# Causal mask of the transposed self-attention scores: mask products on TensorE replaced by selects on GpSimd

## The chip, the cores and the metric

The kernel runs on one core of one Trainium2 chip. The metric is the device time of one execution in microseconds (us), the median of several runs. Engines are named as the profile does: PE is TensorE (PEld its weight loads), DVE is VectorE, ACT is ScalarE, POOL is GpSimd, SP is the queue that starts most transfers.

## What is computed

One decoder layer, post-norm: causal self-attention, cross-attention to a context, and a block with grouped-query attention, a gate and top-1 experts. Each is added to its input and normed. Batch 2, 256 tokens, width 128. The change touches self-attention alone:

```python
# x (2, 256, 128), 16 heads of 8
h = x @ W1 + b1
q, k, v = (h[..., :d], h[..., d:2 * d], h[..., 2 * d:])      # per head
w = jnp.einsum('bhqd,bhkd->bhqk', q, k) / dk
mask = jnp.tril(jnp.ones((S, S), dtype=x.dtype))
w = jax.nn.softmax(w * mask - (1.0 - mask) * NEG_BIG, axis=-1)
a = jnp.einsum('bhqk,bhkd->bhqd', w, v)
a = jnp.swapaxes(a, 1, 2).reshape(B, S, E)
return a @ Wp + bp
```

## The kernel before

**Layout.** Everything is laid out by hand: buffers at fixed offsets, one instruction list per engine, semaphores between them. On each engine instructions run in the order in which they are written, so a wait holds up all that stands behind it. Three stages follow each other: the opening (self-attention, interleaved with the projection of the context to keys and values for the cross-attention), the cross-attention (32 steps over batch and heads), and the last block.

**Self-attention in two passes.** The heads stand in stacks, four in the four row groups of 32 partitions each, each with 32 rows of split parts of q or k. The first pass (`pe_scores`, L480) puts queries on the partitions; VectorE takes the maximum of each row (`dve_max`, L638) and writes it, split in two, into the spare rows of the query stack. After another transpose (`pe_maxrows`, L431; copies at L600 on ScalarE and L605 on VectorE), the second pass (`pe_scoresT`) makes the transposed scores with the row maximum already subtracted, keys on the partitions and queries along the free dimension. So exponentials can be taken straight from PSUM, and their result is the moving operand of the value products. Sums of the exponentials come from a column of ones in the padded values.

**Rounds.** Each pass has six rounds, `(b, kind)` for two batches and three kinds. Kind 0 is the batch's short tile (128 by 128 for each of 16 heads, four per bank); kinds 1 and 2 are the long tile of the first 128 keys against 256 queries, half of the heads each. A round fills four banks, 0 to 3, in two halves of two banks (1024 columns). In the transposed pass the first 128 columns of each block are the diagonal block, where part of the entries lie above the diagonal. Before, each bank starts with a mask product (L504): the identity as weights, `low` (0 or -2^100) spread over the blocks, start=True, and the scores (L513) are added to it with start=False. In rounds 0 to 2 the halves are made one after the other, so that the first can be read sooner; in rounds 3 to 5 the four banks are made together.

**The order around it.** ScalarE takes the exponential of a half (`act_exp`, L616, 1024 columns) into one of three buffers `a.pt[r % 3]`, counted in `s_E`. Round 3 reuses round 0's buffer and waits for both value products of batch 0 (`s_PV`). The value products (`pe_values`, L583) of a batch are two groups of 32: the first needs the rounds of kinds 0 and 1, the second kind 2 as well. Between rounds stand the key chunks of the context (`k_chunk`, three products of 512 columns at L680 to L682, banks 6 and 7), which ScalarE copies as a high part (L1379) and VectorE as the low part (L1829). Each chunk after the first two waits for the low part two before it (`s_kdn`). After the value products come a copy (L1837), transposes back (L594), the norm (L654, L656), a transpose and the output projection (L776, copy at L1392, L783), the residual sum (L1862) and layer norm statistics on VectorE, their root on ScalarE (L1293, L1294), and transposes of the normed rows (L791), from which the cross-attention's queries and latent keys are made. TensorE's order is:

```python
pe_scoresT(pe, a1, 0)
k_chunks(2)
pe_scoresT(pe, a1, 1)
k_chunks(2)
pe_scoresT(pe, a1, 2)
pe_values(pe, a1, 0, 0)
k_chunks(2)
pe_scoresT(pe, a1, 3)
pe_values(pe, a1, 0, 1)
k_chunks(2)
pe_scoresT(pe, a1, 4)
pe_untranspose(pe, a1, 0)
k_chunks(2)
```

then the transposes and projection of batch 0, one key chunk, round 5, `pe_values(1, 0)`, one key chunk, `pe_values(1, 1)`, the transposes of the layer norm, and so on. ScalarE's order is two exponentials of a round, two key copies, and so on; round 5's exponentials follow batch 0's first layer norm root.

**GpSimd.** In the opening it writes constants and zeros (L289 to L305), copies split parts (L318, L320) and makes the low part of the value and key weights (L310). Its next work is the normalizing of the cross-attention's probabilities (L358). `s_po` counts its own chain: one memset, four copies, and much later one more memset. The last block has a self-attention of its own (`a2`), whose passes are other functions; only `pe_values` is shared by both.

Of the kernel before, what the change touches and what calls it, by code (L numbers as in the profile page):

```python
# [17 lines left out]
ALU = mybir.AluOpType  # L18
X = mybir.AxisListType.X

P = 128
# [3 lines left out]
B, S, D, SC = 2, 256, 128, 512  # L25
# [20 lines left out]
def decoder_layer(nc, d_a, d_x, d_ctx, d_cols, d_wkv, d_wq, d_wout, d_g, d_we1, d_we2, d_be, d_out):  # L46
    ctx = ExitStack()
    with ctx:
        def sem(name):
            return ctx.enter_context(nc.semaphore(name))  # L50


        base = 16512
# [56 lines left out]
        ps = ctx.enter_context(nc.psum_tensor("ps", [P, 8, 512], F))  # L110
# [4 lines left out]
        idR = cR[:, 0:P]  # L115
        up = cR[:, P:2 * P]
        low = cR[:, 2 * P:3 * P]

        def attn_buffers(tag, o_qst, o_kst, o_vp, o_pt, o_ots, o_otok, o_ott, o_qs, o_ks, o_h, kgroups):
            a = Attn()  # L120
            a.s_qsplit, a.s_ksplit = sem(tag + "q_split"), sem(tag + "k_split")
            a.s_T, a.s_q_ev, a.s_k_ev = sem(tag + "transposed"), sem(tag + "q_ready"), sem(tag + "k_ready")
            a.s_vp = sem(tag + "v_padded")
            a.s_S, a.s_max, a.s_nm = sem(tag + "scores"), sem(tag + "max_taken"), sem(tag + "negmax_split")
            a.s_q2T, a.s_q2a, a.s_q2d = (sem(tag + n) for n in (
                "q_with_max_T", "q_with_max_ready_act", "q_with_max_ready_dve"))
            a.s_ST, a.s_E, a.s_PV = sem(tag + "scores_t"), sem(tag + "exp_done"), sem(tag + "pv_done")
            a.s_ots, a.s_OT, a.s_O = sem(tag + "o_copied"), sem(tag + "o_untransposed"), sem(tag + "o_normed")
            a.kg = kgroups
            a.qst = at(tag + "qst", 4 * 512, R, o_qst)  # L130


            a.kst = at(tag + "kst", 2048, R, o_kst)
            a.vh = 4 * kgroups
            a.vp = at(tag + "vpad", NT * a.vh * 32, F, o_vp)
            a.pt = [at(f"{tag}pt{i}", 2048, F, o_pt[i]) for i in range(3)]
            a.ots = at(tag + "ots", 1024, F, o_ots)
            a.otok = at(tag + "otok", NT * P, F, o_otok)
            a.ott = at(tag + "ott", NT * P, F, o_ott)
            a.qs = at(tag + "qs", NT * 512, F, o_qs)  # L140
            a.ks = at(tag + "ks", NT * kgroups * P, F, o_ks)
            a.h = at(tag + "h", NT * (P + 64 * kgroups), F, o_h)
            return a

        LAT = o_klh
        a1 = attn_buffers("sa_", LAT + 24 * KB, LAT + 32 * KB, LAT + 40 * KB,
                          [LAT, LAT + 8 * KB, LAT + 16 * KB], o_ot + 4 * KB,
                          o_q, o_q + 2 * KB, LAT, LAT + 8 * KB, LAT + 16 * KB, 4)
# [47 lines left out]
        s_dv, s_ac, s_po = sem("dve_chain"), sem("act_chain"), sem("pool_chain")  # L196
# [56 lines left out]
        def v_bank_before(n):  # L253

            return max((m for m in range(n) if V_BANKS[m] == V_BANKS[n]), default=None)

        block = ctx.enter_context(nc.Block())


# [26 lines left out]
        def _(pool):  # L286
            def max_slots(a):
# [8 lines left out]
                               base=0, pattern=[[-1, P]], channel_multiplier=1).then_inc(s_const, 1)  # L296

            pool.affine_select(out=cS[:, 0:P], in_=cS[:, 0:P], compare_op=ALU.is_ge, fill=NEG,
                               base=0, pattern=[[-1, P]], channel_multiplier=1).then_inc(s_const, 1)
            pool.affine_select(out=cS[:, P:2 * P], in_=cS[:, P:2 * P], compare_op=ALU.is_ge, fill=NEG,  # L300
                               base=0, pattern=[[1, P]], channel_multiplier=-1).then_inc(s_const, 1)
# [5 lines left out]
            def kv_low(s_hi, c0, s_lo):  # L307
                w = slice(c0, c0 + 1024)
                pool.wait_ge(s_hi, 1)
                pool.tensor_tensor(wkvl[:, w], wkv[:, w], wkvh[:, w].bitcast(F), ALU.subtract).then_inc(s_lo, 1)  # L310
# [15 lines left out]
            pool.wait_ge(s_cTl, 2)  # L326
            kv_low(s_khi, 0, s_klo)

            rope = wG[:, G_ROPE:G_ROPE + 32].rearrange("p (t k d) -> p t k d", t=2, k=2)
            ks2 = a2.ks[:, :].rearrange("p (t n r d) -> p t n r d", t=NT, n=4, r=4)  # L330

# [20 lines left out]
            def x_norm(s, u, s_done):  # L352

                slot = (2 * s + u) % 4
                p = pr[:, slot * 768:slot * 768 + 768]
                k = x_col(s, u)
                pool.wait_ge(s_rc, s + 1)
                pool.tensor_tensor(p, p, rc[:, k:k + 1].to_broadcast([P, KT * P]), ALU.mult).then_inc(s_done, 1)  # L358
# [23 lines left out]
            for s in range(1, NS):  # L382
                x_norm(s - 1, 0, s_n0)
                x_norm(s - 1, 1, s_n1)
                if s % 2 == 0 and s <= 2 * NP:
                    q_low(s // 2 - 1)
                if s == 20:
                    pool.wait_ge(s_pv, 16)
                    max_slots(a2)
                if s == 21:  # L390
                    pool.memset(a2.vp[:, :], 0.0).then_inc(s_po, 1)
                    pool.wait_ge(s_po, 6)
                    pool.memset(a2.vp[:, :].rearrange("p (n c) -> p n c", c=32)[:, :, HD:HD + 1],
                                1.0).then_inc(s_zero, 1)
                if s in (26, 27):
                    f_swapped(0, (s - 26,))
# [26 lines left out]

        ROUNDS = [(b, kind) for b in range(B) for kind in range(3)]

        def q_transposes(pe, a, b, bk, s_done):
            for g in range(4):
# [23 lines left out]
        def free_scoresT(a, r, hf):  # L453

            if r % 3 == 0 and (r == 0 or a is a2):
                return a.s_max, (11 if a is a1 else 5 + 2 * r) + hf
            return a.s_E, 2 * (r - 1) + hf + 1

        def pe_scores(pe, a, r):

            b, kind = ROUNDS[r]
            if r % 3 == 0:
# [27 lines left out]
        def pe_scoresT(pe, a, r):  # L490

            b, kind = ROUNDS[r]
            if kind == 0:
                pe.wait_ge(a.s_q2a, b + 1)
                pe.wait_ge(a.s_q2d, b + 1)
            tok = 256 * b
            n = 4 if kind == 0 else 2
            w = 512 // n
            q1 = tok + (P if kind == 0 else 0)
            for quads in ((0, 1), (2, 3)) if r < 3 else ((0, 1, 2, 3),):  # L500
                for j in quads:
                    if j % 2 == 0:
                        pe.wait_ge(*free_scoresT(a, r, j // 2))
                    pe.matmul(ps[:, j, :].rearrange("p (n w) -> p n w", n=n)[:, :, 0:P], idR,  # L504
                              low.unsqueeze(1).to_broadcast([P, n, P]), start=True, stop=False,
                              skip_group_check=True)
                for m in range(n):
                    g = m if kind == 0 else 2 * (kind - 1) + m
                    k0 = 512 * g + tok + (P if kind == 0 else 0)
                    q0 = 512 * g + q1  # L510
                    for j in quads:
                        s = slice(32 * j, 32 * j + 32)
                        last = pe.matmul(ps[:, j, w * m:w * m + w], a.kst[s, k0:k0 + P], a.qst[s, q0:q0 + w],  # L513
                                         start=False, stop=True, skip_group_check=True)
                        if m == n - 1 and j % 2 == 1:
                            last.then_inc(a.s_ST, 1)

        def pe_scores_shared(pe, a, r):


            b, kind = ROUNDS[r]
            if kind == 0:
# [22 lines left out]
        def pe_scoresT_shared(pe, a, r):  # L545

            b, kind = ROUNDS[r]
            if kind == 0:
# [18 lines left out]

        def pe_values(pe, a, b, half):

            pe.wait_ge(a.s_E, 2 * (3 * b + 2 + half))  # L570
            if half == 0:
                pe.wait_ge(a.s_vp, b + 1 if a is a2 else 1)
                if b > 0:
                    pe.wait_ge(a.s_O, 2 * b)
            short = a.pt[(3 * b) % 3]
            long = a.pt[(3 * b + 1 + half) % 3]
            for m in range(2):
                g = 2 * half + m
                for t, (buf, c0, w) in enumerate(((long, 256 * m, 256), (short, P * g, P))):
                    for j in range(4):  # L580
                        head = (4 * g + j) if a.kg > 1 else j
                        v0 = ((2 * b + t) * a.vh + head) * 32
                        last = pe.matmul(ps[32 * j:32 * j + 32, 4 + half, 256 * m + 256 - w:256 * m + 256],  # L583
                                         a.vp[:, v0:v0 + 32], buf[:, 512 * j + c0:512 * j + c0 + w],
                                         start=(t == 0), stop=(t == 1), skip_group_check=True)
            last.then_inc(a.s_PV, 1)
# [33 lines left out]
        def dve_max(dve, a, r, v, need):  # L620

            b, kind = ROUNDS[r]
            t = 2 * b + (0 if kind == 0 else 1)
# [53 lines left out]
        def _(pe):  # L677
# [74 lines left out]
            def k_chunks(m):  # L752
                nonlocal kn
                for _ in range(m):
                    k_chunk(kn)
                    kn += 1
# [4 lines that stand above are left out]
# [1560 lines left out]
```

## Time and profile before

| | us |
|---|---|
| median of 3 runs | 344.09 |
| lowest and highest | 342.13 and 344.87 |
| the profiled execution | 342.16 |
| its span, first to last instruction | 340.4 |
| PE busy | 299.7 (88%) |
| DVE busy | 237.4 (70%) |
| ACT busy | 197.3 (58%) |
| POOL busy | 148.6 (44%) |

A span is the time between the first and the last instruction in one profiled execution; the execution's own time is a little longer. Busy time of TensorE is modelled, since its products overlap: a record starts before the one ahead of it has ended, so records add up to more than the time they fill. The chain of waits doesn't have this overlap. Times of GpSimd's records are rough; the spacing of their starts is better.

### The profile page before, as it was taken

To read this page: it belongs to the slowest core of one execution; us is meant where nothing else is said; L and a number is where in the kernel's file an instruction comes from. 1 tells how busy PE (TensorE), PEld (TensorE's weight loads), DVE (VectorE), ACT (ScalarE), POOL (GpSimd) and SP (SyncE) were. 2 spreads that over 40 slices of the span, in tenths; PEclk is the share of its full clock that TensorE was granted. 3 is DMA by queue.
4 is the path that set the end of the run, shared out by engine and by line. 5 is a ranking of instruction groups with operands and counts; after the bars stand their busy time and mean duration, and the time that the engine had idled before them with its cause. 6 is when DMAs were issued, how large, how long until landed. Compare 5 with 4: busy or idle time off the path is not lost.

```text
span 340.4 us, 7710 instructions
## 1 busy us (share of the span) xinstructions
PE 299.7 (88%) x3082; PEld 236.8 (70%) x3082; DVE 237.4 (70%) x436; ACT 197.3 (58%) x441; POOL 148.6 (44%) x138
## 2 busy tenths in 40 slices
PE   8789999998989999999999998975686779988981
PEld 5667676675678889888988887853455556665761
DVE  5957633788868888888588789448448463775746
ACT  2756685767567787777488789232731842155130
POOL 5501100000059998998587787088390034006200
PEclk9959999999999999999999999999999999979997
DMA  7300000000000000055000000000000000000000
GB/s 271 161 2 0 1 3 2 0 2 0 2 0 2 3 4 2 4 216 225 4 2 2 2 2 3 2 2 3 0 2 0 0 2 0 2 0 0 0 18 16
DMA packets 1924, 8.17 MB, mean 24 GB/s; under 512 B 344, under 2 KB 600, under 8 KB 1632
## 3 DMA queue, kind: packets, MB, share of 16 engines
q1 hardware_dynamic: 1600, 7.14, 5.4%
q8 instruction: 25, 0.41, 0.5%
q10 hardware_dynamic: 288, 0.53, 0.5%
q14 instruction: 11, 0.09, 0.1%
HBM read 7.41 MB, written 0.26 MB: 23 GB/s over the span
## 4 chain that ended last, share of the span: by engine, by line
PE 68%; DVE 15%; ACT 9%; issue 3%; DMA 2%; POOL 2%; POOLq 1%; SPq 0%; DVEq 0%; ACTq 0%
PE ps L999 13%; PE ps L895 9%; PE ps L882 7%; DVE stats L638 4%; PE ps L884 4%; PE ps L680 4%; PE ps L583 3%; ACT ga_pt L616 3%; PE ps L682 3%; PE ps L681 3%; PE ps L1187 2%; PE ps L1141 2%; DMA ctx_tok<-d_ctx 2%; PE ps L1019 2%; PE ps L431 2%
## 5 line engine op out<-in xcount | busy, mean ns | idle before, releaser
L358 POOL TENSOR_TENSOR probs<-probs,rc 128x768 f32<-128x768 f32 x62 | 89.6, 1467 | 79.4 <-DVE rc L1948 79.4
L1933 DVE TENSOR_REDUCE negmax<-ps 128x1 f32<-128x768 f32 x64 | 59.0, 954 | 17.0 <-PE ps L884 16.8
L1466 ACT ACTIVATE probs<-ps,negmax 128x768 f32<-128x768 f32 x64 | 57.2, 898 | 19.8 <-DVE negmax L1933 19.6
L895 PE MATMUL ps<-ident,probs 64*128 64x64 f32 x768 | 58.6, 225 | 0.9 <-DVE probsT L1942 0.9
L895 PEld LDWEIGHTS ps<-ident,probs 64*128 64x128 f32 x768 | 53.0, 138 | 3.7 <-issue 1.3
L1942 DVE COPY probsT<-ps 128x512 f32<-128x512 f32 x56 | 36.1, 681 | 3.8 <-PE ps L895 3.8
L999 PE MATMUL ps<-probsT,vc 128*64 128x128 f32 x512 | 35.0, 279 | 0.5 <-ACT ot L1498 0.5
L638 DVE TENSOR_REDUCE stats<-ps 128x4 f32<-128x1024 f32 (+1 forms) x24 | 28.2, 1217 | 9.5 <-PE ps L480 6.4
L412 POOL TENSOR_TENSOR xm_lo<-mask_rows,h2T_lo 128x512 fp32r<-128x512 f32 x8 | 14.0, 1757 | 47.0 <-ACT mask_rows L1612 47.0
L882 PE MATMUL ps<-kc_hi,q_hi 64*128 64x512 f32 x64 | 31.2, 488 | 1.3 <-ACT probs L1466 1.3
L999 PEld LDWEIGHTS ps<-probsT,vc 128*64 128x64 f32 x512 | 27.3, 136 | 5.5 <-issue 1.8
L882 PE MATMUL ps<-kc_hi,q_lo 64*128 64x512 f32 x64 | 25.3, 395 | 0.0
L882 PE MATMUL ps<-kc_lo,q_hi 64*128 64x512 f32 x64 | 25.1, 392 | 0.0
L1477 ACT ACTIVATE probsT<-ps 128x512 f32<-128x512 f32 x32 | 19.1, 598 | 3.4 <-PE ps L895 2.5
L999 PE MATMUL ps<-probsT,vl 128*64 128x128 f32 x256 | 19.4, 273 | 0.0
L884 PE MATMUL ps<-kl_hi,q_hi 64*128 64x256 f32 x64 | 19.1, 298 | 0.0
L1829 DVE TENSOR_TENSOR kc_lo<-ps,kc_hi 128x512 fp32r<-128x512 f32 x16 | 10.7, 685 | 10.2 <-ACT kc_hi L1379 10.2
L884 PE MATMUL ps<-kl_hi,q_lo 64*128 64x256 f32 x64 | 17.7, 277 | 0.0
L884 PE MATMUL ps<-kl_lo,q_hi 64*128 64x256 f32 x64 | 17.7, 276 | 0.0
L882 PEld LDWEIGHTS ps<-kc_hi,q_hi 64*128 64x128 f32 x64 | 12.0, 187 | 7.3 <-ACT probs L1466 4.6
L1141 PE MATMUL ps<-w_hi,xm_hi 128*128 128x512 f32 x32 | 13.5, 422 | 3.8 <-POOL xm_lo L412 3.0
L999 PEld LDWEIGHTS ps<-probsT,vl 128*64 128x64 f32 x256 | 15.1, 137 | 0.0
(279 smaller groups left out, 747.9 us busy)
## 6 DMA issues: line engine op xcount, KB each, us to landing
w_raw<-d_we SPq DMA_DIRECT2D x1, 2048.0 KB, 7.8
w_raw<-d_we SPq DMA_DIRECT2D x1, 1024.0 KB, 10.9
wA<-d_a SPq DMA_DIRECT2D x1, 768.0 KB, 4.7
wG<-d_g SPq DMA_DIRECT2D x1, 556.0 KB, 11.8
ctx_tok<-d_ctx SPq DMA_DIRECT2D x1, 512.0 KB, 6.8
wkv_raw<-d_wkv ACTq DMA_DIRECT2D x1, 512.0 KB, 7.2
wkv_raw<-d_wkv SPq DMA_DIRECT2D x1, 512.0 KB, 7.9
xq_w<-d_wq SPq DMA_DIRECT2D x1, 512.0 KB, 8.5
```

The costliest lines, as they stand in the source:

```text
L358: pool.tensor_tensor(p, p, rc[:, k:k + 1].to_broadcast([P, KT * P]), ALU.mult).then_inc(s_done, 1)
L412: pool.tensor_tensor(xml[b][:, 512 * j:512 * j + 512].rearrange("p (e t) -> p e t", e=2), mkB[:, 512 * (j % 2):512 * (j % 2) + 512].rearra ...
L638: dve.tensor_reduce(dst, src, X, ALU.max, negate=True).then_inc(a.s_max, 1)
L882: return pe.matmul(bank(2 * hh), qq, kk, start=(m < 2), stop=(m > 3))
L884: return pe.matmul(bank(2 * hh + 1, 0, S), qq, kk, start=(m < 2), stop=(m > 3))
L895: return pe.transpose(out, pr[rows, (slot * KT + kt) * P:(slot * KT + kt + 1) * P], ident[rows, rows])
L999: last = pe.matmul(ps[64 * hh:64 * hh + 64, x_bank(s), 0:P].rearrange("p (h c) -> p h c", h=2), v, p, start=(kt == 0), stop=(kt == KT - 1))
L1141: pe.matmul(bank(t), xmh[b][:, xx], w1h[:, ww], start=(e == 0), stop=False)
L1466: A.activation(pr[:, slot * 768:slot * 768 + 768], ps[:, 2 * u:2 * u + 2, :].rearrange("p a b -> p (a b)")[:, 0:768], ACT.Exp, bias=negmax ...
L1477: A.activation(pT[:, p0:p0 + 512], bank(6), ACT.Copy).then_inc(s_cpA, 1)
L1933: V.tensor_reduce(negmax[:, k:k + 1], ps[:, 2 * u:2 * u + 2, :].rearrange("p a b -> p (a b)")[:, 0:768], X, ALU.max, negate=True).then_inc ...
L1942: V.tensor_copy(pT[:, p0:p0 + 512], bank(bk)).then_inc(s_cpD, 1)
```

## The change

In self-attention's transposed pass the 24 mask products go, and the score products start their banks themselves (start=True). The exponentials above the diagonal are then whatever the scores give. GpSimd, after the weights' low parts, gets twelve selects, one for each half of a round: `sa_causal(r, hf)` waits for the exponential and overwrites with 0, in place, each entry of the diagonal blocks whose query is before its key. `blocks` is 8 for kind 0 (1024 elements a partition) and 4 for the others (512). Each select counts in `s_po`, which stands at 5 before them and at 17 after. `pe_values` of `a1` waits for the selects where it waited for the exponentials; `a2` is as it was. A later wait on `s_po` goes from 6 to 18. The waits for free banks stay on `s_E`. `ROUNDS` moves up in the file.

```diff
@@ -254,6 +254,8 @@
 
             return max((m for m in range(n) if V_BANKS[m] == V_BANKS[n]), default=None)
 
+        ROUNDS = [(b, kind) for b in range(B) for kind in range(3)]
+
         block = ctx.enter_context(nc.Block())
 
 
@@ -326,6 +328,18 @@
             pool.wait_ge(s_cTl, 2)
             kv_low(s_khi, 0, s_klo)
 
+            def sa_causal(r, hf):
+
+                blocks = 8 if ROUNDS[r][1] == 0 else 4
+                p = a1.pt[r % 3][:, 1024 * hf:1024 * hf + 1024].rearrange("p (n w) -> p n w", n=blocks)[:, :, 0:P]
+                pool.wait_ge(a1.s_E, 2 * r + hf + 1)
+                pool.affine_select(out=p, in_=p, compare_op=ALU.is_ge, fill=0.0, base=0,
+                                   pattern=[[0, blocks], [1, P]], channel_multiplier=-1).then_inc(s_po, 1)
+
+            for r in range(len(ROUNDS)):
+                sa_causal(r, 0)
+                sa_causal(r, 1)
+
             rope = wG[:, G_ROPE:G_ROPE + 32].rearrange("p (t k d) -> p t k d", t=2, k=2)
             ks2 = a2.ks[:, :].rearrange("p (t n r d) -> p t n r d", t=NT, n=4, r=4)
 
@@ -389,7 +403,7 @@
                     max_slots(a2)
                 if s == 21:
                     pool.memset(a2.vp[:, :], 0.0).then_inc(s_po, 1)
-                    pool.wait_ge(s_po, 6)
+                    pool.wait_ge(s_po, 18)
                     pool.memset(a2.vp[:, :].rearrange("p (n c) -> p n c", c=32)[:, :, HD:HD + 1],
                                 1.0).then_inc(s_zero, 1)
                 if s in (26, 27):
@@ -423,7 +437,6 @@
 
 
 
-        ROUNDS = [(b, kind) for b in range(B) for kind in range(3)]
 
         def q_transposes(pe, a, b, bk, s_done):
             for g in range(4):
@@ -498,12 +511,8 @@
             w = 512 // n
             q1 = tok + (P if kind == 0 else 0)
             for quads in ((0, 1), (2, 3)) if r < 3 else ((0, 1, 2, 3),):
-                for j in quads:
-                    if j % 2 == 0:
-                        pe.wait_ge(*free_scoresT(a, r, j // 2))
-                    pe.matmul(ps[:, j, :].rearrange("p (n w) -> p n w", n=n)[:, :, 0:P], idR,
-                              low.unsqueeze(1).to_broadcast([P, n, P]), start=True, stop=False,
-                              skip_group_check=True)
+                for j in quads[::2]:
+                    pe.wait_ge(*free_scoresT(a, r, j // 2))
                 for m in range(n):
                     g = m if kind == 0 else 2 * (kind - 1) + m
                     k0 = 512 * g + tok + (P if kind == 0 else 0)
@@ -511,7 +520,7 @@
                     for j in quads:
                         s = slice(32 * j, 32 * j + 32)
                         last = pe.matmul(ps[:, j, w * m:w * m + w], a.kst[s, k0:k0 + P], a.qst[s, q0:q0 + w],
-                                         start=False, stop=True, skip_group_check=True)
+                                         start=True, stop=True, skip_group_check=True)
                         if m == n - 1 and j % 2 == 1:
                             last.then_inc(a.s_ST, 1)
 
@@ -567,7 +576,10 @@
 
         def pe_values(pe, a, b, half):
 
-            pe.wait_ge(a.s_E, 2 * (3 * b + 2 + half))
+            if a is a1:
+                pe.wait_ge(s_po, 5 + 2 * (3 * b + 2 + half))
+            else:
+                pe.wait_ge(a.s_E, 2 * (3 * b + 2 + half))
             if half == 0:
                 pe.wait_ge(a.s_vp, b + 1 if a is a2 else 1)
                 if b > 0:
```

## Rows read from the trace of the kernel before

**Rows 1.** The page, part 1: busy time by engine, share of span.

```profile
PE 299.7 (88%) x3082; PEld 236.8 (70%) x3082; DVE 237.4 (70%) x436; ACT 197.3 (58%) x441; POOL 148.6 (44%) x138
```

**Rows 2.** Table of stretches: length, busy time (instructions) by engine, clock, DMA share, GB/s.

```profile
40.00:56.70 16.70, 16.70 (x163) 12.18 (x164) 6.63 (x10) 10.49 (x14) 0.00 (x0) 1.00 0.01 2
56.70:69.20 12.50, 11.52 (x121) 8.42 (x122) 8.75 (x25) 10.12 (x17) 0.00 (x0) 1.00 0.00 1
```

**Rows 3.** Groups by line, 39.9 to 69.2 us: busy, mean ns; idle before.

```profile
L504 PE MATMUL ps<-const_r 128*128 128x256 f32 (+1 forms) x24 | 5.9, 339 | 0.2 <-ACT sa_pt L616 0.2
```

**Rows 4.** Chain of waits, 38 to 96 us: start, length, what.

```profile
41.91 0.66 PE ps L504 x2
42.57 0.59 PE ps L513 x8
...
46.00 0.23 PE ps L504 x2
...
46.66 0.43 PE ps L504 x2
47.10 0.43 PE ps L513 x3
...
50.64 1.44 PE ps L583 x32
...
53.67 0.93 PE ps L504 x4
...
56.71 1.95 ACT sa_pt L616 x2
...
58.70 0.50 PE ps L504 x2
...
59.71 1.92 ACT sa_pt L616 x2
...
64.44 0.48 PE ps L504 x4
...
67.69 1.47 PE ps L583 x32
```

**Rows 5.** Timeline of ScalarE: start, length, what [idle before].

```profile
43.28 2.20 ACT L616 ACTIVATE sa_pt<-ps 128x1024 f32<-128x1024 f32 x2 [0.74 <-PE ps L513]
...
46.71 1.94 ACT L616 ACTIVATE sa_pt<-ps 128x1024 f32<-128x1024 f32 x2
...
58.53 1.09 ACT L1379 ACTIVATE kc_hi<-ps 128x512 fp32r<-128x512 f32 x2
...
65.59 1.92 ACT L616 ACTIVATE sa_pt<-ps 128x1024 f32<-128x1024 f32 x2
```

**Rows 6.** Timeline of GpSimd, from the first instruction.

```profile
1.68 0.29 POOL L298 TENSOR_SCALAR_AFFINE_SELECT const_f<-const_f 128x128 f32<-128x128 f32 x1
1.92 0.29 POOL L300 TENSOR_SCALAR_AFFINE_SELECT const_f<-const_f 128x128 f32<-128x128 f32 x1
...
3.08 1.80 POOL L303 MEMSET sa_vpad<- 128x2048 f32 x1
...
8.49 0.65 POOL L318 COPY sa_qs<-sa_qs 128x256 f32<-128x256 f32 x1 [3.25 <-ACT sa_qs L1308]
...
10.40 0.40 POOL L318 COPY sa_qs<-sa_qs 128x256 f32<-128x256 f32 x1 [0.72 <-ACT sa_qs L1308]
...
11.84 2.39 POOL L310 TENSOR_TENSOR wkv_lo<-wkv_raw,wkv_hi 128x1024 fp32r<-128x1024 f32 x1 [0.70 <-DVE sa_ks L1784]
```

**Rows 7.** Timeline of VectorE: the first low parts of key chunks.

```profile
46.00 1.36 DVE L1829 TENSOR_TENSOR kc_lo<-ps,kc_hi 128x512 fp32r<-128x512 f32 x2 [2.76 <-ACT kc_hi L1379]
```

**Rows 8.** Table of stretches of 1 us where the clock fell and rose.

```profile
15.00:16.00 1.00, 0.01 (x1) 0.01 (x1) 1.00 (x2) 0.94 (x3) 0.00 (x0) 1.00 0.00 0
...
18.00:19.00 1.00, 0.64 (x10) 0.30 (x8) 1.00 (x8) 0.39 (x2) 0.00 (x0) 0.76 0.00 0
...
25.00:26.00 1.00, 1.00 (x7) 0.72 (x4) 0.77 (x1) 0.77 (x3) 0.00 (x0) 0.83 0.00 0
```

## Prediction

> **What bounds the kernel now.** I read the page first, then the stretch in which the edit lies, engine by engine, then the chain of waits, and last GpSimd from its first instruction. The page says that TensorE is busy 88% of the span [rows 1]. The edited passes lie between 41.9 and 69.2 us. In the table of stretches TensorE has no idle time from 40.0 to 56.7 and 11.52 us of work in the next 12.5, at a granted clock of 1.00, while GpSimd does nothing in either [rows 2]. Grouped by line, the 24 mask products (L504) show 5.9 us, but these records overlap [rows 3]. The chain gives each piece without overlap [rows 4]: it runs over TensorE until 56.71, then over two exponentials, the masks and scores of round 4, two more exponentials, and on through the layer norm. So nearly all mask products lie on it. But ScalarE sits close behind: its exponentials of rounds 0 and 1 start at 43.28 and 46.71, and between them it does nothing but two copies of key chunks (1.23 us, from 45.48 to 46.71) [rows 5]. A saving on TensorE can become a wait for ScalarE there. That is why I follow the order through the four engines and don't just add up TensorE's time.
>
> **What goes.** Round 0 has two mask pairs of 0.66 each (the second is as long as the first). Round 1 has 0.23 and 0.43; the larger one includes the return from 32-row scores to a full-height product. Round 2 repeats this. Round 3 loses 0.93, round 4 the 0.50 behind its exponentials, round 5 0.48 [rows 4]. The sum is 1.32 + 0.66 + 0.66 + 0.93 + 0.50 + 0.48 = 4.55 us. This is the bound from above, if TensorE alone set the pace.
>
> **What comes.** Twelve selects on GpSimd. Those of rounds 0 and 3 touch 1024 elements a partition, the other eight 512. The trace has this operation at 128 elements only: two of them start at 1.68 and 1.92, 0.24 apart, and last 0.29 [rows 6]. From below: at the rate of the memset, 1.80 for 2048 or 0.88 ns an element, a select takes 0.90 for 1024 and 0.45 for 512. From above: with two inputs a tensor-tensor takes 2.39 for 1024, so 1.2 for 512; eight small selects, 1.9 to 2.3, are under that. The quick copy takes 0.40 for 256, or 1.6 ns an element with its fixed part. A select has one input as the copy has, and the fixed part in its small record is not paid eight times, so I take 1.3 for 1024 and 0.7 for 512. GpSimd's own work costs nothing: it is empty from here to the cross-attention. What counts is the wait of the value products, which now goes to the selects. Behind it in TensorE's order stand the next key chunks, scores and transposes, from which ScalarE and VectorE copy.
>
> The first copy of 256 took 0.65, the later one 0.40 [rows 6], so a neighbour can hold up a select by 0.25. The Trainium skill (page "SBUF — State Buffer", section "SBUF: two separate sides") says that GpSimd shares a port pair with VectorE and that whoever holds it makes the other wait for the whole instruction. The longer copy agrees with that. By it the last select could wait for a VectorE operation of the layer norm, and the gain worked out below would be some 0.3 smaller. The sum goes by the rows alone.
>
> **Following the order.** All times are of the profiled execution.
> (a) Round 0. TensorE leaves the transposes at 41.91. The first half's scores take 0.59 [rows 4] and are there at 42.5, not 43.16. ScalarE has just made its copy of the queries then, so the first exponential starts at 42.6 in place of 43.28: 0.68 earlier. ScalarE keeps its own pace from there: round 1's exponentials end at 47.95, not 48.65 [rows 5].
> (b) TensorE has round 0's scores at 43.1, two key chunks (1.59, as from 52.08 to 53.67) at 44.7 and round 1's scores (twice 0.43) at 45.55 [rows 4]. Key chunk 2 needs VectorE's first low part, which started at 46.00 and takes 0.68 [rows 7]. TensorE came for chunk 2 at 47.53, with 0.85 to spare; now the low part is there at 46.0 and TensorE waits 0.5. Two chunks and round 2's scores bring it to 48.5.
> (c) The first value products need round 1's last select. GpSimd takes round 0 from 43.65 to 46.2, keeps up with round 1 and ends 0.7 behind its last exponential: 48.65. The products start there, not at 50.64 [rows 4]: 2.0 earlier. Of the 2.64 us that TensorE no longer needs up to here, 0.65 has become waiting.
> (d) From there to the end of the second value products there is only TensorE's work: 1.44, two chunks 1.59, round 3's scores and the products 2.08 (54.60 to 56.68). It was 50.64 to 56.68, now it is 0.93 less, from 48.65 to 53.75. Round 2's select (51.15 + 0.7 = 51.85) is done before 52.3, when it is wanted. The gain is 2.9.
> (e) Round 3's exponentials wait for these products, as before, and carry the 2.9. Round 4's scores would be another 0.50 sooner, but ScalarE has two key copies to make first: it was free for round 4 at 59.62 [rows 5], and the chain has its start at 59.71 [rows 4]. Only 0.1 of the 0.5 counts, and I take none. Round 5's exponentials follow projection and layer norm, so they run from 62.7 to 64.6 instead of 65.59 to 67.51 [rows 5]. The 0.48 of round 5 counts for nothing either.
> (f) The last value products started at 67.69 [rows 4], 0.18 after the exponentials. TensorE is now ready for them at 67.69 - 2.9 - 0.48 = 64.3, but the last select ends at 64.6 + 0.7 = 65.3. With a hop they start at 65.35, and the gain falls from 2.9 to 2.3. All later work hangs on this: the transposes of the layer norm, the copies, the projections.
>
> The sum: 4.55 removed, less 0.65 in (c), 0.5 and 0.48 in (e) and 0.6 in (f), leaves 2.3. The execution profiled took 342.16 us, 340.4 of it the span: so 339.9. The three runs shown have a median of 344.09, from 342.13 to 344.87, and the profiled one stands at their low end. A run like it would be at 339.9, one like the median at 341.8. I forecast between them, 341.0.
>
> With the selects at the lower price (0.90, 0.45) the gain is 2.6: 339.5. With 2.0 and 1.0, round 0's selects end at 47.65 and round 1's at 49.65, the first values gain 0.95, the second 1.87, and the last select ends 1.0 behind the last exponential and its line of two: a gain of 0.9, 341.2.
>
> **Rivals.**
> *The select costs what a two-input operation costs* (2.4 and 1.2). Then GpSimd is the slowest engine of the opening: round 0 until 48.45, round 1 until 50.85, first values at 50.9, 0.26 later than before. The 0.93 of round 3 makes it 0.67 sooner. Round 5's two selects stand in line and end 2.4 behind its first exponential: the last values start at 68.35 against 67.69. Slower by 0.65: 342.8. It decides from about 2.25 us for 1024. For it: the engine's slowest row. Against: one input only, and a small select of 0.29. Chance 0.12.
> *TensorE sets the pace after all*, and all it loses is won: 4.55, 337.6. Chance 0.06, since ScalarE stands close behind in rounds 0, 1 and 4.
> *The gain is lost further on.* Past 69 us VectorE and ScalarE alternate on the chain, and an order that fits the old times may wait elsewhere. No change, 342.2. Chance 0.13; I find no such wait in the order, as every engine's work there follows the last value products.
> *The clock falls.* TensorE was idle from 15 to 16 us and for parts of the next three; its granted clock fell to its lower level (1.2 GHz) at 18 and was back in the microsecond from 25 [rows 8]. The change makes gaps of 0.5 at 45.5 and of 1.0 before the last values, the one of 0.9 before the projection was there. They are 4 or more us apart and shorter, so 0.07. It would cost half of some 7 us: 339.9 + 3.5 = 343.4. The Trainium skill (page "TensorE: Matmul & The Clock Gate", Part 1) has this clock follow how busy TensorE has lately been. The fall at 18 agrees with that; by it the new gaps alone are a danger.
> The forecast itself has the rest, 0.62.
>
> **Chances and range.** A measurement of this kernel can't tell 1% (3.4 us) from no change. 2.3 us is 0.7%, so "within 1%" leads, with 0.74. Faster by more needs the second rival, or the forecast with a scatter of 1 us in its favour: 0.22. Slower by more needs the fall of the clock and an unlucky scatter, or selects dearer than all rows: 0.04. The range of 8 in 10 runs from 339.0 (the lower price in a quick run) to 343.6 (the rivals of 342.8 and 343.4 in a quick run, the forecast in a slow one).
>
> **What would show it.** Selects of 1.3 and 0.7 us. First exponential 0.7 earlier. First value products at about 48.7, released by GpSimd; the second ending at about 53.8. Round 4's exponentials right behind ScalarE's key copies. A new idle time of about 1 us on TensorE before the last value products, released by GpSimd. The transposes of the layer norm 2.3 earlier, and this difference unchanged at the end of the span. It is wrong if a select of 1024 takes over 2 us, if the granted clock is under 1.00 anywhere from 40 to 80 us, or if the difference shrinks past 70 us.

## The result and the profile after

The changed kernel takes 339.98 us (median), the kernel before 342.56, each over 18 runs on the same chips. The ratio is 0.9928, with a 95% interval from 0.9906 to 0.9950: 2.5 us faster, within 1%. One run of the changed kernel took 1261 us and is left out of the ratio. The forecast was 341.0 us, in a range from 339.0 to 343.6. The profiled execution took 339.71 us with a span of 338.0.

The page after, part 1. TensorE has 24 instructions and 4.2 us less, GpSimd 12 instructions and 9.5 us more.

```profile
PE 295.5 (87%) x3058; PEld 233.1 (69%) x3058; DVE 237.2 (70%) x436; ACT 196.7 (58%) x441; POOL 158.1 (47%) x150
```

The table of stretches (columns as in [rows 2]) for the same pieces of work: from the transposes to the end of the second value products, and from there to the end of the last. TensorE, which had no idle time in the first of them, now has 1.1 us, and 2.5 in the second. The clock stayed full.

```profile
39.80:53.20 13.40, 12.26 (x147) 8.79 (x148) 6.54 (x10) 9.96 (x14) 4.69 (x6) 1.00 0.01 2
53.20:66.10 12.90, 10.36 (x113) 7.13 (x114) 8.88 (x25) 9.92 (x17) 4.69 (x6) 1.00 0.01 1
```

The chain of waits after, which answers to [rows 4]: start, length, what.

```profile
41.76 0.72 PE ps L522 x16
...
42.50 1.94 ACT sa_pt L628 x2
44.44 0.98 ACT kc_hi L1391 x2
45.42 1.84 ACT sa_pt L628 x2
...
47.32 0.65 POOL sa_pt L336
...
48.01 1.51 PE ps L595 x32
...
51.11 0.60 PE ps L522 x16
51.70 1.48 PE ps L595 x32
...
53.21 1.94 ACT sa_pt L628 x2
55.15 0.98 ACT kc_hi L1391 x2
56.13 1.84 ACT sa_pt L628 x2
...
61.91 1.84 ACT sa_pt L628 x2
...
63.81 0.65 POOL sa_pt L336
...
64.59 1.51 PE ps L595 x32
```

Where TensorE led before, ScalarE leads now through rounds 0 and 1, a select ends its share, and another select stands before the last value products. All sixteen score products of round 0 take 0.72 us. Before, each half's eight took 0.59 behind its masks [rows 4]. The two halves use different row groups, and with no mask between them they run side by side: in round 3, where the products alternate over all four groups, sixteen take 0.60 in both kernels, no longer than eight over two groups.

The selects, grouped by line and shape (busy, mean ns; idle before), answer to [rows 6]: 1.09 us for 1024 elements, 0.64 for 512.

```profile
L336 POOL TENSOR_SCALAR_AFFINE_SELECT sa_pt<-sa_pt 128x512 f32<-128x512 f32 x8 | 5.1, 638 | 7.9 <-ACT sa_pt L628 7.9
L336 POOL TENSOR_SCALAR_AFFINE_SELECT sa_pt<-sa_pt 128x1024 f32<-128x1024 f32 x4 | 4.3, 1094 | 12.0 <-ACT sa_pt L628 12.0
```

And TensorE's waits in this stretch (who waited for whom: us in total, times, longest):

```profile
PE ps L595 <- POOL sa_pt L336: 1.3, 2, 1.1
PE ps L795 <- ACT sa_ott L1404: 0.8, 1, 0.8
PE ps L692 <- DVE kc_lo L1841: 0.7, 1, 0.7
```

The opening ends 3.05 us sooner: GpSimd's first normalizing in the cross-attention starts at 91.39 instead of 94.44. Of this, 0.14 lies ahead of the transposes (39.80 against 39.94), where nothing was changed. At the end of the span only 2.4 are left (338.0 against 340.4). So there are two questions: why the opening gave more than the forecast 2.3, and where 0.65 went after it.

### The profile page after: what moved, and what is told of

Read it like the earlier page. It is cut to its first block, busy times and chain, and to the rows that moved or that the text cites. A ratio compares the mean times of both kernels' runs of the same rounds, so it can differ in the third digit from the quotient of the medians.

```text
span 338.0 us, 7678 instructions
## 1 busy us (share of the span) xinstructions
PE 295.5 (87%) x3058; PEld 233.1 (69%) x3058; DVE 237.2 (70%) x436; ACT 196.7 (58%) x441; POOL 158.1 (47%) x150
## 4 chain that ended last, share of the span: by engine, by line
PE 63%; DVE 15%; ACT 12%; issue 3%; DMA 2%; POOL 2%; POOLq 1%; DVEq 0%; SPq 0%; ACTq 0%
PE ps L1011 13%; PE ps L907 9%; PE ps L894 7%; DVE stats L650 4%; PE ps L896 4%; ACT ga_pt L628 3%; PE ps L692 3%; ACT sa_pt L628 3%; PE ps L595 3%; PE ps L1153 2%; PE ps L694 2%; PE ps L693 2%; DMA ctx_tok<-d_ctx 2%; PE ps L1031 2%; PE ps L1154 2%
## 5 line engine op out<-in xcount | busy, mean ns | idle before, releaser
L336 POOL TENSOR_SCALAR_AFFINE_SELECT sa_pt<-sa_pt 128x512 f32<-128x512 f32 (+1 forms) x12 | 9.4, 790 | 19.9 <-ACT sa_pt L628 19.9
L1153 PE MATMUL ps<-w_hi,xm_hi 128*128 128x512 f32 x32 | 14.2, 443 | 3.8 <-POOL xm_lo L426 3.0
```

Source lines behind the costliest of these rows:

```text
L1153: pe.matmul(bank(t), xmh[b][:, xx], w1h[:, ww], start=(e == 0), stop=False)
```

## The experiments

Each was profiled once and timed in 6 to 12 executions, against the kernel before on the same chip. Expectations were written down before the runs. Since the time before the transposes differs a little between executions (they start between 39.6 and 40.4 us, in no order that follows the edits), the table counts the value products from there. "Rest" is the time from GpSimd's first normalizing to the end of the span. "Lost" adds up, over the rows of 1 us from 80 us to 8 us before the end, 1 minus the granted clock. All in us, but the ratio.

| kernel | transposes at | first values | last values | rest | lost | ratio to before |
|---|---|---|---|---|---|---|
| before | 39.94 | +10.63 | +27.72 | 245.96 | 1.7 | |
| changed | 39.80 | +8.21 | +24.79 | 246.61 | 3.4 | 0.9928 |
| after_again | 39.92 | +8.21 | +24.79 | 246.08 | 1.7 | 0.9927 |
| no_select | 39.89 | +7.94 | +23.82 | 247.88 | 5.1 | 0.9898 |
| both | 40.17 | +10.63 | +28.42 | 246.47 | 3.4 | 1.0043 |
| select_twice | 40.09 | +10.90 | +30.12 | 247.80 | 5.1 | 1.0029 |
| masks_0 | 39.79 | +9.28 | +25.87 | 246.02 | 3.4 | 0.9958 |
| masks_2 | 40.09 | +9.03 | +25.61 | 248.90 | 6.8 | 0.9976 |
| masks_3 | 39.59 | +8.21 | +25.70 | 246.13 | 3.4 | 0.9963 |
| masks_45 | 39.89 | +8.21 | +25.05 | 248.62 | 6.8 | 0.9955 |
| last_masked | 40.07 | +8.21 | +24.08 | 245.83 | 1.7 | 0.9915 |
| masked_1_5 | 40.21 | +7.97 | +23.85 | 247.64 | 5.1 | 0.9918 |
| after_filled | 40.37 | +8.22 | +24.79 | 245.91 | 1.7 | 0.9862 |
| filled_1_5 | 40.23 | +7.96 | +23.83 | 245.91 | 1.7 | 0.9859 |

**The two parts apart.** `no_select` takes the selects out and lets the value products wait for the exponentials; it leaves the causal mask out. `both` keeps masks and selects.

```diff
 no_select: SELECTED = ()
-            for r in range(len(ROUNDS)):
+            for r in SELECTED:
                 sa_causal(r, 0)
                 sa_causal(r, 1)
...
-                pe.wait_ge(s_po, 5 + 2 * (3 * b + 2 + half))
+                pe.wait_ge(s_po, 5 + 2 * sum(r < 3 * b + 2 + half for r in SELECTED))
+                if 3 * b + 1 + half not in SELECTED:
+                    pe.wait_ge(a.s_E, 2 * (3 * b + 2 + half))
 both: MASKED = (0, 1, 2, 3, 4, 5)
+                    if r in MASKED:
+                        pe.matmul(ps[:, j, :].rearrange("p (n w) -> p n w", n=n)[:, :, 0:P], idR,
+                                  low.unsqueeze(1).to_broadcast([P, n, P]), start=True, stop=False,
+                                  skip_group_check=True)
...
-                                         start=True, stop=True, skip_group_check=True)
+                                         start=r not in MASKED, stop=True, skip_group_check=True)
```

> The changed kernel without its twelve selects: the value products wait for the exponentials, and nothing zeroes what lies above the diagonal, so the causal mask is left out. Theory A (value products wait for selects in two places): first value products at 47.8 instead of 48.0, the last at 63.6 instead of 64.6, so 1.0 us faster than the changed kernel, about 3.4 us faster than the kernel before. Rival B (the selects are hidden, TensorE's own work sets the pace): the same time as the changed kernel. Rival C (the selects also slow VectorE through a shared port): VectorE's operations in the opening get shorter by a tenth or more, and the gain is over 1.5 us.

> Mask products as in the kernel before and the twelve selects too. Theory A: the first value products are not held up (the last select of round 1 ends at 49.3, wanted at 50.6), the last ones start at 68.3 instead of 67.7, so 0.6 us slower than the kernel before. Rival B (selects hidden): no difference from the kernel before, under 0.1. Rival C (shared port): more than 1.2 us slower, with longer VectorE operations beside the selects.

The last value products come 0.97 us earlier without selects (expected 1.0) and 0.70 later with selects added to the old kernel (expected 0.6). The first ones move by 0.27 and 0.00. The ratio of `no_select`, 0.9898 (0.9865 to 0.9932), is 3.5 us under the kernel before, as expected. That of `both`, 1.0043 (1.0015 to 1.0070), just holds the expected 0.6 us. Rival B (selects hidden) is out by both. The ratio of `both` alone would leave room for rival C (VectorE slowed, more than 1.2 us). The trace doesn't: VectorE's low parts take as long beside selects as without them. Here they are in the kernel before, the changed one and `no_select`, 40 to 70 us:

```profile
L1829 DVE TENSOR_TENSOR kc_lo<-ps,kc_hi 128x512 fp32r<-128x512 f32 x12 | 8.0, 686 | 10.2 <-ACT kc_hi L1379 10.2
L1841 DVE TENSOR_TENSOR kc_lo<-ps,kc_hi 128x512 fp32r<-128x512 f32 x13 | 8.6, 684 | 7.7 <-ACT kc_hi L1391 7.7
L1845 DVE TENSOR_TENSOR kc_lo<-ps,kc_hi 128x512 fp32r<-128x512 f32 x13 | 8.6, 684 | 7.5 <-ACT kc_hi L1395 7.5
```

In `both` this is the last wait, in the chain (start, length, what):

```profile
65.91 1.84 ACT sa_pt L634 x2
...
67.81 0.65 POOL sa_pt L337
...
68.59 1.51 PE ps L601 x32
```

Together the four kernels make a square. Masks off is worth 3.90 without selects and 3.63 with them (28.42 - 24.79), selects on cost 0.97 and 0.70. The sum of the removed masks by the chain was 4.55.

**A dearer select.**

```diff
 select_twice
-                pool.affine_select(out=p, in_=p, compare_op=ALU.is_ge, fill=0.0, base=0,
-                                   pattern=[[0, blocks], [1, P]], channel_multiplier=-1).then_inc(s_po, 1)
+                for k in range(2):
+                    ins = pool.affine_select(out=p, in_=p, compare_op=ALU.is_ge, fill=0.0, base=0,
+                                             pattern=[[0, blocks], [1, P]], channel_multiplier=-1)
+                    if k == 0:
+                        n_twice[0] += 1
+                        ins.then_inc(s_zero2, 1)
+                        pool.wait_ge(s_zero2, n_twice[0])
+                ins.then_inc(s_po, 1)
```

> Every select made twice, the second after the first: 2.2 to 2.3 us for 1024 elements and 1.3 to 1.4 for 512. This is the rival of the prediction in which a select costs as much as a two-input operation. Theory A: GpSimd becomes the slowest engine of rounds 0 and 1, round 1's last select ends at 50.8, the first value products start at 50.9, the last ones at 68.5, 3.9 us later than in the changed kernel, and the time is 0.8 us over that of the kernel before. Rival B (selects hidden): the time of the changed kernel. Rival D (only the two waits grow, each by one select): 0.7 at the first and 0.7 at the last value products, 1.4 us over the changed kernel.

GpSimd becomes the slowest engine of rounds 0 and 1, as theory A says: the first value products start at 50.99 (expected 50.9). The last come 5.33 us later than in the changed kernel, not 3.9. The difference lies between the first and the second value products: 5.17 us from 50.99 to 56.16, against 3.62 from 48.01 to 51.63. The rows show why. TensorE had waited 2.88 us for the selects, and one microsecond later its granted clock went to half. Columns as in [rows 8]:

```profile
49.00:50.00 1.00, 0.00 (x0) 0.00 (x0) 0.35 (x1) 1.00 (x2) 0.99 (x2) 1.00 0.02 8
50.00:51.00 1.00, 0.01 (x1) 0.01 (x2) 0.00 (x0) 0.35 (x1) 0.93 (x3) 1.00 0.00 0
51.00:52.00 1.00, 1.00 (x24) 0.74 (x28) 0.00 (x0) 0.00 (x0) 0.93 (x2) 1.00 0.00 0
52.00:53.00 1.00, 1.00 (x17) 0.48 (x9) 0.00 (x0) 0.00 (x0) 0.93 (x3) 0.52 0.00 0
53.00:54.00 1.00, 1.00 (x3) 0.81 (x4) 0.00 (x0) 0.00 (x0) 0.53 (x1) 0.50 0.00 0
54.00:55.00 1.00, 1.00 (x3) 0.76 (x3) 0.00 (x0) 0.56 (x1) 0.00 (x0) 0.50 0.00 0
55.00:56.00 1.00, 1.00 (x18) 0.44 (x16) 0.69 (x1) 0.36 (x2) 0.00 (x0) 0.78 0.00 0
```

5.33 less the 1.55 that this stretch grew is 3.8, close to theory A's 3.9. Rival D's 1.4 is out. By the time the kernel is slower than before: 1.0029 (1.0003 to 1.0055). So the rival "the select costs what a two-input operation costs" was a real way to lose: 3.8 us are more than the 2.93 that the change gained in the opening, and the fall of the clock came on top.

**Round by round.** Masks of some rounds put back, selects kept; only `MASKED` differs: `(0,)`, `(2,)`, `(3,)`, `(4, 5)`.

> The changed kernel with the mask products of round 0 put back (selects stay). It tests step (a) of the prediction, where the gain came out too small: ScalarE was taken to keep its own pace of the kernel before. Theory F (ScalarE was itself waiting for TensorE inside rounds 0 and 1): with these masks the two exponentials of round 0 take 2.20 us again instead of 1.94, the second key copy waits for its chunk, round 1's exponentials start 1.1 us later than in the changed kernel, and the last value products 1.1 later. Rival G (step (a) as it was written, ScalarE's start alone counts): 0.7 us later.

> The changed kernel with the mask products of round 2 put back (selects stay). Theory A: TensorE, which waited 0.2 us for the selects behind this round, makes the scores 1.0 us later (its masks and the switches between full-height and 32-row products), so the first and the last value products come 0.8 us later. Rival B (masks cost what the chain of the kernel before showed, 0.66, and the select hides none of it): 0.66. Rival E (ScalarE sets the pace): under 0.2.

> The changed kernel with the mask products of round 3 put back (selects stay). Theory A (between the first and the second value products only TensorE works on the chain): the second value products, and all behind them, 0.93 us later, so 0.9 us slower than the changed kernel. Rival E (ScalarE's exponentials and key copies set the pace there too): under 0.3 us.

> The changed kernel with the mask products of rounds 4 and 5 put back (selects stay): 8 products, 0.98 us by the chain of the kernel before. Theory A (ScalarE's key copies and the root of the layer norm release these exponentials, TensorE has idle time behind both): 0.1 us slower than the changed kernel at most, the idle time before the last value products 0.5 smaller. Rival B (TensorE sets the pace): 1.0 us slower.

Round 0 costs 1.08 us at the last value products (theory F: 1.1; step (a) as written: 0.7). Its exponentials show the reason. ScalarE in `masks_0`, then in the changed kernel:

```profile
43.13 2.20 ACT L634 ACTIVATE sa_pt<-ps 128x1024 f32<-128x1024 f32 x2 [0.74 <-PE ps L528]
45.22 1.26 ACT L1397 ACTIVATE kc_hi<-ps 128x512 fp32r<-128x512 f32 x2
46.38 1.94 ACT L634 ACTIVATE sa_pt<-ps 128x1024 f32<-128x1024 f32 x2
```

```profile
42.50 1.94 ACT L628 ACTIVATE sa_pt<-ps 128x1024 f32<-128x1024 f32 x2
44.32 1.09 ACT L1391 ACTIVATE kc_hi<-ps 128x512 fp32r<-128x512 f32 x2
45.28 1.97 ACT L628 ACTIVATE sa_pt<-ps 128x1024 f32<-128x1024 f32 x2
```

From one round's exponentials to the next ScalarE needs 2.78 us when it is never kept waiting. With the masks it took 3.25 here, since the second half's scores and the second key chunk came late. It took 3.43 in the kernel before [rows 5], where round 1's exponentials (46.71) also had to wait for that round's first scores, done at 46.66 [rows 4]. Round 2 costs 0.82 (theory A: 0.8), round 3 0.91 (0.93). Rounds 4 and 5 together cost 0.26 where the old chain had 0.98 for their masks: nearly hidden, but not within the 0.1 expected, partly because round 4's exponentials start some 0.17 later (2.96 behind round 3's instead of 2.78). TensorE's idle time before the last value products went from 1.14 to 0.67, as expected. In `masks_45`, round 3's exponentials, round 4's and the last value products:

```profile
53.30 1.94 ACT L634 ACTIVATE sa_pt<-ps 128x1024 f32<-128x1024 f32 x2 [1.47 <-PE ps L601]
56.26 1.95 ACT L634 ACTIVATE sa_pt<-ps 128x1024 f32<-128x1024 f32 x2
64.94 1.51 PE L601 MATMUL ps<-sa_pt,sa_vpad 128*32 128x256 f32 x32 [0.67 <-POOL sa_pt L337]
```

By time alone all four would be undecided, since their ratios (0.9955 to 0.9976) have intervals that overlap that of the changed kernel. In `masks_45`, 0.9955 (0.9936 to 0.9975), most of the distance lies behind the opening, in the column "lost". What a round's masks cost is read from the opening of the traces.

**Masks where TensorE waits anyway.**

```diff
 last_masked: MASKED = (5,), SELECTED = (0, 1, 2, 3, 4)
 masked_1_5:  MASKED = (1, 5), SELECTED = (0, 2, 3, 4)
+                pe.wait_ge(s_po, 5 + 2 * sum(r < 3 * b + 2 + half for r in SELECTED))
+                if 3 * b + 1 + half not in SELECTED:
+                    pe.wait_ge(a.s_E, 2 * (3 * b + 2 + half))
```

> Round 5 alone as it was: its mask products are made by TensorE and its two selects are dropped, so the last value products wait for the exponentials. The output is complete. Theory A: the mask products (0.48 us) fit in TensorE's idle time, the last value products start at 63.8 instead of 64.6, 0.75 us faster than the changed kernel, 3.2 us faster than the kernel before. Rival B (TensorE sets the pace): 0.5 us slower than the changed kernel.

> As the kernel with round 5 masked on TensorE, and round 1 too: its mask products (0.66 us) stand where TensorE waits 0.7 us for VectorE's first low part. The output is complete. Theory A: round 1's exponentials start when they did, the first value products at 47.8 instead of 48.0, in all 0.95 us faster than the changed kernel and 0.2 faster than the one with round 5 alone. Rival B (TensorE sets the pace): 1.1 us slower than the changed kernel.

The last value products start 0.71 and 0.94 us earlier than in the changed kernel (expected 0.75 and 0.95). By the opening, these two rounds are better masked on TensorE, in time that it spends waiting: 0.71 for round 5 and another 0.23 for round 1 (expected 0.2). The selects that `masked_1_5` keeps, in rounds 0, 2, 3 and 4, cost next to nothing: its last value products come 0.03 behind those of `no_select`. The ratios, 0.9915 (0.9884 to 0.9945) and 0.9918 (0.9889 to 0.9947), are lower than 0.9928, but the intervals overlap: timing doesn't separate them from the changed kernel. It can't, as long as what follows scatters by more than the opening gains.

**What happens after the opening.**

> The changed kernel once more, unedited, to see how far two profiled executions of one program agree. Theory A (the opening gives its gain up to the last value products, and what the end of the span shows beside it is the granted clock of the last block): the last value products again at 64.6 us and GpSimd's first normalizing at 91.4, within 0.1, while the last block may be longer or shorter by some tenths, with the clock under 1.00 in other stretches. Theory B (something in the last block waits for a fixed time): opening and last block both as before, within 0.1.

The opening came out the same to 0.01 us, and the rest 0.5 us shorter. So the same program shows both. Over all rows of the table the rest goes with the time lost to the lower clock: 245.8 to 246.1 where 1.7 us were lost, 246.0 to 246.6 for 3.4, 247.6 to 247.9 for 5.1, 248.6 and 248.9 for 6.8. The first two groups touch, so it matters too where the clock falls. (It also falls in the last 8 us of every execution, which the column leaves out.) These are the two other places in the changed kernel, one row of each:

```profile
262.00:263.00 1.00, 1.00 (x4) 0.81 (x3) 1.00 (x1) 0.41 (x1) 0.00 (x0) 0.50 0.00 0
279.00:280.00 1.00, 1.00 (x4) 0.76 (x3) 0.38 (x1) 0.00 (x0) 0.00 (x0) 0.50 0.00 0
```

and the one of the kernel before:

```profile
300.00:301.00 1.00, 1.00 (x5) 0.70 (x4) 1.00 (x1) 0.00 (x0) 0.00 (x0) 0.50 0.00 0
```

That is a correlation. To test it, TensorE was kept busy in waits of the last block, with transposes that nobody reads:

```diff
 after_filled, filled_1_5
+            def keep_busy(n):
+                for _ in range(n):
+                    pe.transpose(bank(6, 384, 512), ident[:, :], ident[:, :])
...
+            keep_busy(12)
             pe_maxrows(pe, a2, 0, 4)
+            keep_busy(5)
             pe_scoresT_shared(pe, a2, 0)
             pe_scoresT_shared(pe, a2, 1)
+            keep_busy(12)
             pe_scoresT_shared(pe, a2, 2)
+            keep_busy(9)
```

and 6, 7, 5 and 8 in front of four later waits (eight groups in all).

> The changed kernel with 64 extra transposes of the identity into an unused part of a bank, 0.12 us each, put in front of seven waits of TensorE in the first half of the last block, each group shorter than the wait behind it. They compute nothing that is used. Theory A (what differs between executions after 230 us is the granted clock, which falls after waits of TensorE): the stretches at 1.2 GHz between 230 and 285 us go, the time lost to the lower clock by the rows falls from 1.7 to 6.8 us down to 0 to 1.7, and the median falls by 0.5 to 1 us against the changed kernel. Rival B (a fixed wait elsewhere, clock of no weight): the time is the same or longer by up to 0.5, as the extra transposes hold up those behind them.

> The kernel with rounds 1 and 5 masked on TensorE and the same 64 extra transposes in the last block. The output is complete. Theory A: last value products 0.95 us earlier than in the changed kernel, as without the transposes, and the clock as in the other filled kernel: about 1.5 to 2 us faster than the changed kernel. Rival B: 0.5 to 0.9 us faster than the changed kernel.

In both profiles there is no fall between 230 and 290 us, and 1.7 us lost is left, between 294 and 299. The rest is 245.91 in both. By itself this shows little: the kernel before and `last_masked` had just one fall as well, with a rest of 245.96 and 245.83. The first group, for example, fills 1.47 us of a wait, of which 0.52 stays. The last of these rows is the same wait in the changed kernel, 1.83 us:

```profile
231.72 1.47 PE L1206 MATMUL ps<-ident 128*128 128x128 f32 x12
233.71 1.09 PE L444 MATMUL ps<-ident,ga_qs 128*128 128x128 f32 x8 [0.52 <-DVE ga_qs L658]
...
233.04 1.09 PE L444 MATMUL ps<-ident,ga_qs 128*128 128x128 f32 x8 [1.83 <-DVE ga_qs L658]
```

The ratios are 0.9862 (0.9826 to 0.9897) and 0.9859 (0.9828 to 0.9890). That is 0.7% under the changed kernel's 0.9928: 2.3 us for `after_filled`, where 0.5 to 1 was expected, and 2.4 for `filled_1_5`, where 1.5 to 2 was. Rival B of both is out. The six runs of `filled_1_5` lie between 338.14 and 338.88, while those of `masked_1_5`, the same kernel without the extra transposes, lie between 338.74 and 341.88 (on another chip, where the kernel before took 343.02 instead of 342.60).

So the extra transposes were worth about as much as the change studied here. That all of it comes from the last block is not shown. Of every execution the mean granted clock is known, and only of the profiled one where it fell: 0.966 to 0.981 in the 17 runs of the changed kernel, 0.978 to 0.992 in the six of `after_filled`. A mean of 0.992 over 335.8 us leaves 2.7 us lost in the whole execution. The profiled one, with 0.978, lost 3.4 before 26 us and 2.0 in its last 8 us alone, where nothing was filled. So in that run the clock must also have fallen less outside the filled waits, and why is open.

The best kernel measured is one of these two; which, the six runs of each don't tell (medians 337.98 and 338.26). The opening of the second is 0.96 shorter, but its median is not: its mean clock was 0.978 to 0.988.

## Why the prediction was right

- **The bound from above, and what is hidden.** 4.55 us of masks on the chain; the square gives 3.6 to 3.9 for their removal. Right in kind: ScalarE, VectorE and GpSimd took the difference.
- **The price of a select** (1.3 and 0.7): 1.09 and 0.64. Too high, nearer to the memset's rate. The prediction feared that a select held up by VectorE could cost 0.3. None was: all eight small ones took 0.64. The difference between the two sizes, 0.455 us for 512 elements, is 0.89 ns an element, that of the memset [rows 6]; the fixed part is 0.18.
- **Step (a): this one failed in size.** The first exponential came at 42.50 (forecast 42.6), but "ScalarE keeps its own pace" was wrong. I read its old spacing as its own work, though [rows 5] show 2.20 us for a pair of exponentials beside 1.94 for others. Round 1's exponentials started at 45.28, not 46.0: 1.43 gained instead of 0.68 (1.29 if counted from the transposes). `masks_0` shows the same from the other side, 1.08 instead of 0.7.
- **Step (b).** TensorE waited 0.71 for VectorE's low part (forecast 0.5).
- **Step (c).** First value products at 48.01, released by a select (forecast 48.65). All of the 0.64 comes from (a): from the end of round 1's exponentials to the products it is 0.76, forecast 0.7.
- **Step (d).** 48.01 to the end of the second at 53.19: 5.18 (forecast 5.1). `masks_3` confirms the 0.93 of round 3 with 0.91.
- **Step (e).** Rounds 4 and 5 count for little, as said: 0.26 of 0.98. "None" was 0.2 too strict: round 4's exponentials followed round 3's by 2.78 instead of 2.98. The copies' records are as long as before (1.09), but a record starts some 0.13 before the one ahead of it has ended unless it waits. So what looked like 0.1 of waiting, 59.62 to 59.71, was 0.2. The changed kernel:

```profile
53.21 1.94 ACT L628 ACTIVATE sa_pt<-ps 128x1024 f32<-128x1024 f32 x2 [1.47 <-PE ps L595]
55.03 1.09 ACT L1391 ACTIVATE kc_hi<-ps 128x512 fp32r<-128x512 f32 x2
55.99 1.98 ACT L628 ACTIVATE sa_pt<-ps 128x1024 f32<-128x1024 f32 x2
```

- **Step (f).** TensorE waits for the last select: 1.14 us (forecast about 1). The last value products came 3.07 earlier, or 2.93 counted from the transposes, where 2.3 was forecast. The difference is (a), which brought the second value products 0.56 earlier than forecast, and the 0.2 of (e). The cheaper select gave nothing here: from the end of the exponentials to the products it is 0.85 with both hops, forecast 0.75.
- **The gain at the lower price of a select** (2.6): the working takes the cheaper select off at the last value products alone. By its own steps the first ones gain too, up to 48.5, when TensorE is ready, and the gain would be about 2.75. Nothing hangs on it.
- **"This difference unchanged at the end of the span": wrong.** 3.05 at 91 us became 2.4. The rival of the falling clock was looked for only in the gaps that the change makes in the opening; there the clock stayed full. It fell in the last block, in the kernel before as well, at places that differ between executions of one program.

So the forecast of a 2.3 us gain met a measured 2.5, and the closeness is in part luck, since two errors were opposite: the opening gave 0.7 more, and in the profiled execution the last block took 0.65 back. The forecast time of 341.0 was 1.0 high, since it leaned halfway to a median of three runs (344.09) that 18 runs put at 342.56.

Of the rivals, "TensorE sets the pace" is refuted by `masks_45`, `last_masked` and `masked_1_5` (0.26 later, 0.71 and 0.94 earlier, where it had 1.0, 0.5 and 1.1 later). The costly select was refuted by its price, and its consequence was confirmed by `select_twice`. "The gain is lost further on" had the right place and not the mechanism: no wait for a fixed time, but the clock.

What stays open: what exactly decides where in the last block the clock falls in one execution and not in the next, how much of the 2.3 us of the extra transposes comes from the waits that they fill, and which of the eight groups are needed. That was not tried.

## What to carry to other kernels

Moving a mask from the matrix engine to an idle engine puts that engine's latency behind the last exponential. It pays in rounds where the matrix engine is the one others wait for (here 0, 2 and 3), and costs where it waits anyway and the last select of a group is waited for (here 1 and 5), so choose round by round. An engine's spacing in a trace is its own pace only if none of its records is longer than usual and none waits; look at that before you carry it into a forecast. And before judging a change of under 1%, look at what the granted clock does in the rest of the kernel: here what it did moved the rest of the kernel by up to 3.1 us, more than the change was worth, and with TensorE's waits filled the kernel gained about as much again.

## What was unexpected of the hardware

- A select over 1024 elements takes 1.09 us, 4.5 times the 0.24 of one over 128, for 8 times the elements. Beside VectorE's work no select was longer than this.
- Score products of 32 rows in four row groups: sixteen took 0.72 us where two groups of eight with masks ahead took 0.66 + 0.59, twice.
- One wait of 2.88 us on TensorE was followed by 3.4 us at its lower clock, which cost another 1.55. From 95 to 330 us, where the changed kernel's waits are 1.8 us at most, the clock fell in one to four places per execution. With 64 unused transposes in eight of those waits, some 0.12 us each, the kernel was about 2 us faster.
